# The prologue of a decoder layer: transfers of the first batch's parts on two queues each, products of ones on TensorE, and an earlier turn of the first maxima rows

**Trace summary.** One profiled execution on the slowest core, in us unless ns is written; L12 is line 12 of the kernel. 1 busy time (PEld: TensorE's weight loads), 2 busy tenths in 40 slices (PEclk: granted clock), 3 DMA queues, 4 the chain that ended last, 5 costly groups with the idle time before them and its releaser, 6 DMA issues.

```text
span 1501.8 us, 47847 instructions
## 1 busy us (share of the span) xinstructions
PE 1415.6 (94%) x18578; PEld 933.3 (62%) x18578; DVE 969.3 (65%) x1679; ACT 859.7 (57%) x1966; POOL 392.7 (26%) x677
## 2 busy tenths in 40 slices
PE   7999999999999998999998998999999999999990
PEld 3344444544445454544443446888999999999980
DVE  6777788888888886788986963656333333333326
ACT  3477788877778776777866783333333333333320
POOL 1211121222222224221224212445422222222223
PEclk9799999999999999999999999999999999999995
DMA  5324232444344323322432234233422222222216
GB/s 162 89 67 147 69 86 86 129 118 128 112 114 137 98 69 111 86 79 72 138 93 90 76 105 130 57 76 89 94 44 37 37 41 39 37 37 37 39 23 227
DMA packets 112270, 131.55 MB, mean 88 GB/s; under 512 B 26064, under 2 KB 89824, under 8 KB 111920
## 3 DMA queue, kind: packets, MB, share of 16 engines
q1 hardware_dynamic: 95328, 103.25, 24.1%
q0 software_dynamic: 14000, 19.48, 7.5%
q10 hardware_dynamic: 2720, 5.77, 1.0%
HBM read 76.51 MB, written 51.94 MB: 86 GB/s over the span
## 4 chain that ended last, share of the span: by engine, by line
PE 82%; DVE 8%; DMA 4%; issue 4%; ACT 1%; another core or an unknown queue 1%; SPq 1%; POOL 0%; DVEq 0%; POOLq 0%; ACTq 0%
PE pa L1094 16%; PE pb L1106 15%; PE pa L874 14%; PE pb L874 13%; PE po L1041 12%; PE px L874 7%; DVE neg L1369 4%; PE px L867 2%; DMA attention_out<-space 1%; ACT w_sb L1181 1%; PE po L970 1%; DMA x<-space,y_tag 1%; PE px L945 1%; PE pb L867 1%
## 5 line engine op out<-in xcount | busy, mean ns | idle before, releaser
L1369 DVE TENSOR_REDUCE neg<-pa 128x1 f32<-128x1024 f32 x512 | 611.9, 1213 | 106.8 <-PE pa L874 80.2
L1181 ACT ACTIVATE w_sb<-pb 128x512 f32<-128x512 f32 x996 | 589.3, 598 | 159.0 <-PE pb L874 118.4
L874 PE MATMUL pb<-w_sb 99*32 99x512 bf16 x3984 | 397.8, 383 | 14.5 <-ACT w_sb L1181 9.8
L874 PE MATMUL pa<-w_sb 96*32 96x512 bf16 (+1 forms) x4208 | 330.0, 386 | 9.8 <-DVE neg L1369 9.5
L1299 ACT ACTIVATE space<-pa,b1T_sb 128x128 f32<-128x128 f32 x568 | 154.4, 382 | 318.7 <-PE pa L1094 314.6
L1041 PE MATMUL po<-w_sb,space 128*32 128x256 f32 x4048 | 311.9, 380 | 0.2
L1094 PE MATMUL pa<-xgT,attn_t 128*128 128x128 f32 x2272 | 269.0, 275 | 1.5 <-DVE attn_t L1671 1.5
L1094 PEld LDWEIGHTS pa<-xgT,attn_t 128*128 128x128 f32 x2272 | 266.1, 192 | 6.3 <-issue 1.8
L1106 PE MATMUL pb<-w_sb,space 128*128 x1136 | 260.8, 380 | 0.4 <-DMA w_sb<-w 0.4
L1106 PEld LDWEIGHTS pb<-w_sb,space 128*128 128x128 f32 x1136 | 209.6, 191 | 25.6 <-issue 0.7
L823 POOL DMA_INDIRECT x<-space,y_tag x71 | 116.0, 1633 | 353.9 <-DVE space L1736 288.8
(11 more groups left out here) (215 smaller groups left out, 990.4 us busy)
## 6 DMA issues: line engine op xcount, KB each, us to landing
xg<-x_by_expert SPq DMA_DIRECT2D x71, 130.0 KB
w_sb<-w SPq DMA_DIRECT2D x17, 512.0 KB, 5.2
attention_out<-space SPq DMA_DIRECT2D x64, 128.0 KB
q_parts<-w_sb SPq DMA_DIRECT2D x48, 128.0 KB
w_sb<-q_parts SPq DMA_DIRECT2D x64, 96.0 KB, 2.5
w_sb<-k_parts SPq DMA_DIRECT2D x64, 96.0 KB, 2.9
w_sb<-w SPq DMA_DIRECT2D x6, 1024.0 KB, 9.1
k_parts<-w_sb SPq DMA_DIRECT2D x45, 128.0 KB
```

What stands on the lines that cost most here:

```text
L874: mm = pe.matmul(out[at:end], lhsT[:, at:end], rhs, start=start, stop=stop, tile_position=(0, at))
L1181: act.activation(ex_of(n)[:, half * HALF:(half + 1) * HALF], score_bank(n, half), ACT.Exp, scale=SCALE).then_inc(e_done, 1)
L1369: dve.tensor_reduce(neg[i % 2][:, t:t + 1], pa[n % 2][:, :], AX.X, ALU.max, negate=True).then_inc(max_done, 1)
```

**Starting point.**

| | before |
|---|---|
| time, median of 3 runs | 1505.44 us (1503.76 to 1506.39) |
| profiled execution, time | 1503.61 us |
| its span | 1501.8 us |
| TensorE busy | 1415.6 us, 94% of the span |
| VectorE busy | 969.3 us, 65% |
| ScalarE busy | 859.7 us, 57% |
| GpSimd busy | 392.7 us, 26% |
| chain that ended last: TensorE, VectorE, DMA, issue | 82%, 8%, 4%, 4% |

**Task.**

```python
def attention(x, w_q, w_k, w_v, w_o):          # x: (4, 1024, 256)
    q, k, v = (heads(x @ w.T) for w in (w_q, w_k, w_v))   # 16 heads of 16
    scores = einsum('bqhd,bkhd->bhqk', q, k) * 16 ** -0.5
    out = einsum('bhqk,bkhd->bqhd', softmax(scores), v)
    return concat(out) @ w_o.T

x = layernorm(x + attention(x, w_q, w_k, w_v, w_o))
x = layernorm(x + cross_attention(x, ctx))      # one head, 77 keys a batch
x = layernorm(x + experts(x))                   # top 2 of 8, relu, 256 -> 1024 -> 256
```

**Change tried.**

- The loads of x and of the weights of Q and K are issued by SyncE and ScalarE in turn, with a semaphore of their own for each weight; the first projection waits for one weight alone.
- The stores of the first batch's parts go out from SyncE (Q groups) and GpSimd (K groups); GpSimd issues the loads of the cross-attention behind its stores.
- For the first two heads SyncE loads the q parts and ScalarE the k parts, each behind the stores of its kind; ScalarE issues them between its last split and its first copy of V.
- TensorE runs 26 products of ones (128x128) ahead of its wait for x.
- VectorE turns the first head's maxima behind maxima tile 8 instead of 10 (counted from 0).

```diff
--- before.py
+++ after.py
@@ -337,7 +337,7 @@
         pY = [pb[i][:, 0:D] for i in range(2)]
 
 
-        w_in, v_in, x_in, x_next = sem("w_in"), sem("v_in"), [sem(f"x_in{c}") for c in range(2)], sem("x_next")
+        w_in, v_in, x_in, x_next = [sem(f"w_in_{n}") for n in "qk"], sem("v_in"), [sem(f"x_in{c}") for c in range(2)], sem("x_next")
         const_in, cross_in = sem("const_in"), sem("cross_in")
         first_out = [[sem(f"first_out_{n}{m}") for n in "qk"] for m in range(KD)]
         parts_out = [sem(f"parts_out_{n}") for n in "qk"]
@@ -402,6 +402,37 @@
 
         def load_w2(eng, e, f=slice(0, FT)):
             eng.dma_start(g.w2_sb[:, e, f], g.w2[e].rearrange("(f p) d -> p f d", p=P)[:, f]).then_inc(g.w2_in.sem, 16)
+
+        def store_parts(eng, b, i, source, landed):
+            c, m, which = group(b, i)
+            dram, rows = ((q_dram, Q_ROWS), (k_dram, K_ROWS))[which]
+            head = b * H + m * PER
+            for r, name in enumerate(rows):
+                eng.dma_start(dram[head:head + PER, HD * r:HD * (r + 1), c * HALF:(c + 1) * HALF],
+                              source[:, "hml".index(name), :]).then_inc(landed, 16)
+
+        def store_first(eng, i):
+            c, m, which = group(0, i)
+            eng.wait_ge(first_l, i + 1)
+            store_parts(eng, 0, i, first_part[i], first_out[m][which])
+
+        def load_parts(eng, i, which):
+
+            at = 0
+            for n in (3, 2, 1):
+                rows = slice(at, at + HD * n)
+                if which == 0:
+                    eng.dma_start(qs[i % RING][rows, :], q_dram[i, HD * (3 - n):3 * HD]).then_inc(loaded[i % RING], 16)
+                else:
+                    eng.dma_start(ks[i % RING][rows, :], k_dram[i, 0:HD * n]).then_inc(loaded[i % RING], 16)
+                at += HD * n
+
+        def load_first_x(eng, c, k):
+            eng.dma_start(x0[:, k, c * HALF:(c + 1) * HALF], g.xT[k * P:(k + 1) * P, c * HALF:(c + 1) * HALF]
+                          ).then_inc(x_in[c], 16)
+
+        def load_w_qk(eng, which):
+            eng.dma_start(w_qk[:, which], (g.wqT, g.wkT)[which].rearrange("(k p) n -> p k n", p=P)).then_inc(w_in[which], 16)
 
         W2_LOADS = NE + 1
         halves = [slice(i * FT // 2, (i + 1) * FT // 2) for i in range(2)]
@@ -449,21 +480,12 @@
             @block.sync
             def _(sp):
                 def store_group(b, i):
-                    c, m, which = group(b, i)
-                    dram, rows = ((q_dram, Q_ROWS), (k_dram, K_ROWS))[which]
-                    if b == 0:
-                        sp.wait_ge(first_l, i + 1)
-                        source, landed = first_part[i], first_out[m][which]
-                    else:
-                        n = nth(b, i)
-                        sp.wait_ge(l_done, n)
-                        if n > 2:
-                            sp.wait_ge(parts_out[which], 48 * ((n - 1) // 2))
-                        source, landed = part[:, which], parts_out[which]
-                    head = b * H + m * PER
-                    for r, name in enumerate(rows):
-                        sp.dma_start(dram[head:head + PER, HD * r:HD * (r + 1), c * HALF:(c + 1) * HALF],
-                                     source[:, "hml".index(name), :]).then_inc(landed, 16)
+                    n = nth(b, i)
+                    which = i % 2
+                    sp.wait_ge(l_done, n)
+                    if n > 2:
+                        sp.wait_ge(parts_out[which], 48 * ((n - 1) // 2))
+                    store_parts(sp, b, i, part[:, which], parts_out[which])
 
                 def load(i):
                     b, m = divmod(i // PER, KD)
@@ -476,12 +498,8 @@
                                 sp.wait_ge(first_out[m][which], 96)
                             else:
                                 sp.wait_ge(parts_out[which], 48 * (4 * (b - 1) + 3 + m))
-                    at = 0
-                    for n in (3, 2, 1):
-                        rows = slice(at, at + HD * n)
-                        sp.dma_start(qs[i % RING][rows, :], q_dram[i, HD * (3 - n):3 * HD]).then_inc(loaded[i % RING], 16)
-                        sp.dma_start(ks[i % RING][rows, :], k_dram[i, 0:HD * n]).then_inc(loaded[i % RING], 16)
-                        at += HD * n
+                    for which in range(2):
+                        load_parts(sp, i, which)
 
                 def store_neg(i):
                     sp.wait_ge(neg_t, i + 1)
@@ -563,19 +581,18 @@
                         settle(sp, g.settled_dma)
                     sp.dma_start(xg[tile % XS][:, :], g.xe_dram[bass.ds(row, P), :]).then_inc(xg_in[tile % XS], 16)
 
-                for which, w in enumerate((g.wqT, g.wkT)):
-                    sp.dma_start(w_qk[:, which], w.rearrange("(k p) n -> p k n", p=P)).then_inc(w_in, 16)
+                load_w_qk(sp, 0)
                 for c in range(2):
-                    for k in range(KD):
-                        sp.dma_start(x0[:, k, c * HALF:(c + 1) * HALF], g.xT[k * P:(k + 1) * P, c * HALF:(c + 1) * HALF]
-                                     ).then_inc(x_in[c], 16)
+                    load_first_x(sp, c, 0)
                 sp.dma_start(w_v[:, :, :], g.wvT.rearrange("(k p) n -> p k n", p=P)).then_inc(v_in, 16)
-                for i in range(4):
-                    store_group(0, i)
-                load(0)
-                load(1)
-                for i in range(4, GROUPS):
-                    store_group(0, i)
+                for i in range(0, 4, 2):
+                    store_first(sp, i)
+                sp.wait_ge(first_out[0][0], 96)
+                for i in range(2):
+                    load_parts(sp, i, 0)
+                for i in range(4, GROUPS, 2):
+                    store_first(sp, i)
+                sp.wait_ge(first_out[0][1], 96)
                 load(2)
                 load_x(0)
                 store_neg(0)
@@ -691,6 +708,8 @@
                 one = g.ones[:, :]
                 for c in range(2):
                     pool.wait_ge(x_in[c], 16 * KD)
+                for i in range(1, GROUPS, 2):
+                    store_first(pool, i)
                 pool.dma_start(c_x[:, :, :], g.ctxT.rearrange("(k p) n -> p k n", p=P)).then_inc(cross_in, 16)
                 for i, w in enumerate((g.cWk, g.cWqT, g.cWv)):
                     pool.dma_start(c_w[:, i], w.rearrange("(k p) n -> p k n", p=P)).then_inc(cross_in, 16)
@@ -1044,10 +1063,15 @@
                     if n % 2:
                         mm.then_inc(pv_done, 1)
 
-                pe.wait_ge(w_in, 32)
+
+                pe.wait_ge(set_up, 1)
+                for _ in range(26):
+                    whole(banks[1][:, 0:P], g.ones[:, :], g.ones[:, :], True, True)
                 pe.wait_ge(x_in[0], 16 * KD)
                 for i in range(GROUPS):
                     c, m, which = group(0, i)
+                    if i < 2:
+                        pe.wait_ge(w_in[which], 16)
                     if i == 2:
                         pe.wait_ge(x_in[1], 16 * KD)
                     if i >= 4:
@@ -1266,11 +1290,17 @@
                     if s == 7 and since == 0 and done >= 1:
                         gap_exp(done - 1)
 
+                load_first_x(act, 0, 1)
+                load_w_qk(act, 1)
+                load_first_x(act, 1, 1)
                 for i in range(GROUPS):
                     first_high(i)
                     if i:
                         first_middle(i - 1)
                 first_middle(GROUPS - 1)
+                act.wait_ge(first_out[0][1], 96)
+                for i in range(2):
+                    load_parts(act, i, 1)
                 for t in range(TB):
                     act.wait_ge(first_made, GROUPS + t + 1)
                     take_v(banks[t % 4], 0, t, first_v)
@@ -1692,7 +1722,7 @@
                 dve.memset(spare_rows, 0.0).then_inc(spare_set, 1)
                 for n in range(2 * LEAD):
                     maxima(n)
-                    if n == TB + 2:
+                    if n == TB:
                         turn_neg(0)
                 for p in range(PAIRS):
                     if p + LEAD < PAIRS:
```

**Estimate beforehand.** TensorE and the work feeding it were taken to bind. V delay +1.8 us less the 1.06 us wait gave +0.7, about +0.2 with projections 0.5 us earlier: no change, 1505.6 us, range 1502.4 to 1508.4 us.

**Effect.** Change in run time: +0.46%.

The kernel with the change takes 1513.17 us (median of 10 runs) beside 1505.44 us before. One of the ten runs took 1752.31 us at a mean granted clock of 0.80, where the others had 0.97 to 0.98; without it the ratio is 1.0046, 95% interval 1.0032 to 1.0059, so the kernel is slower by about 6.9 us (the medians lie 7.7 us apart). The forecast was 1505.6 us, no change, in a range of 1502.4 to 1508.4 us.

A forecast was written before the change was run, and what follows sets the result against it.

The forecast's parts named there:

- The ones were said to cost what they save: TensorE's prologue: ones need 6.1 us at full pace, start projections 2.6 us later; full pace saves roughly 2.7 us.
- the 0.5 us that the sum took for earlier projections: Prologue projections: ending 0.5 us earlier, within the 0.8 us give or take, brings the sum from +0.7 to about +0.2 us.
- That x would land earlier: Start of TensorE's projections: the ones end near 9.5 us, after x lands even at the old 6.86 us; buys nothing.
- ScalarE's issues were said to delay the last V products: Prologue: six k loads take 2.8 us ahead of ScalarE's V copies; score products for the maxima start 1.8 us later.
- The way to slower that was named: TensorE idles near 27 us for V copies, its pace halves, last four V products take 3.4 us more: 1509.3 us.
- The earlier turn was said to take away the 1.06 us: First head's maxima: turning two maxima sooner (2.4 us) removes TensorE's 1.06 us wait for maxima rows, and no more.
- That the change costs what it moves the pipeline's start, and nothing behind it: Whole kernel: the sum is the shift of the first exponential score product, 49.78 us before; the end moves as much.

**Why the prediction was wrong.**

The kernel became slower by 0.46% (interval 0.32% to 0.59%; the medians are 1513.17 us and 1505.44 us), where no change was forecast, 1505.6 us. There are two causes, and they add up within their intervals: ScalarE issues six loads ahead of its copies of V, about 4.4 us, and the products of ones lengthen TensorE's program, about 3 us. With the six loads given back to SyncE the kernel took 1508.58 us (ratio 1.0017, interval 1.0002 to 1.0032); with the ones left out as well, 1505.07 us (ratio 0.9997, interval 0.9987 to 1.0006), which is the time before the change. The rest of the change, stores on two queues, x on two queues and the earlier turn, is worth nothing that can be measured.

- **The ones were said to cost what they save, right for the projections.** They take 8.69 us, against 6.1 us forecast at full pace and about 2.5 us more for the half pace at their start. They end at 9.74 us, and the projections stand at 13.02 us where they stood at 13.01; the 0.5 us that the sum took for earlier projections had no row behind it and did not come. That x would land earlier was said to be worth nothing; it did not even do so: the parts of x that the first product needs had landed at 7.05 us, against 6.72 us before.
- **ScalarE's issues were said to delay the last V products (tiles of V's projection, four of eight) by 1.8 us: the mechanism was right, the term was mis-sized.** The first score product for the maxima came 5.6 us later. The term was 2.8 us for six issues at a pitch of 0.46 us. ScalarE first waited 0.74 us for the k stores to land (25.48 to 26.22 us), and its issues took 4.15 us, the last two 1.12 and 1.14 us instead of 0.44. At that time GpSimd was issuing stores and the loads of the cross-attention, and the DMA engines' share rose to 0.90 between 28 and 30 us. That the crowding lengthened the two issues is argued from this; no run separated it, and with the same prologue and only the later loads in another order the six took 3.16 us and the first score product came 3.8 us later. On transfers from several engines the Trainium skill, page "DMA: Bandwidth & Descriptors", section "Issuing engines are not separate DMA queues", says that they all end on the same 16 DMA engines and that spreading them saves only the time of issuing. The trace agrees, since between 24 and 36 us three queues took 55.1%, 23.2% and 9.3% of the time of the same 16 engines; and here even the issuing time was not saved but moved to an engine with work to do.
- **The way to slower that was named came in part.** TensorE was idle for 3.91 us for want of the copies of V and then stood at a granted clock of 0.50, which is its level of 1.2 GHz, from 30.5 to 33.9 us. The last four V products took 5.2 us instead of 3.45, 1.8 us more; 3.4 us had been named, for all of them at half pace. (The 1509.3 us named with it do not come out of its terms: 1505.6 and 3.4 us make 1509.0 us.)
- **The earlier turn was said to take away the 1.06 us that TensorE waited for the first maxima rows, right.** That wait is gone. In sum ScalarE's first exponential came at 54.90 us instead of 50.53, 4.4 us later, where 0.2 to 0.7 us were expected.
- **That the change costs what it moves the pipeline's start, and nothing behind it, was the step that failed altogether.** The ones' instructions stood at nothing in the sum. The shift, by which an instruction starts later than the same one before the change, grew from 4.4 us at the pipeline's start to 8.4 us at the end, in a stretch that the prologue does not touch. With the six loads given back the pipeline started 1.0 us earlier than before the change, and the kernel still took 0.17% longer. The cause is the ones: alone in the kernel before they cost 0.27% (1510.82 us, interval 0.15% to 0.39%), and 26 short products with as many instructions, which do hardly any work and end 3.4 us before x lands, cost 0.42% (1512.62 us, interval 0.27% to 0.56%). So the instructions cost, and not the work.
- **What the instructions do, by the traces.** TensorE's instructions come by DMA, 16 KB at a time, about every 7 us in the stream of heads, and a packet holds one DMA engine for 0.9 to 1.5 us, seldom longer (2.2 us at most). The packets go by TensorE's count of instructions, so 104 more at the start move all later packets against the heads' schedule, and here the packets moved onto transfers that small chains wait for. The store of the softmax reciprocals took 3.0 to 3.8 us instead of about 1.55 us at the second and third of eight places in each of six kernels with additional products (long or short), and in three without only at the fourth. TensorE waited for maxima rows near 131-138 us for 2.2 to 3.5 us in the six kernels with additional products, 1.0 to 1.3 us in the three without. That they cost by way of the packets rests on this pattern: over the nine kernels 20 of 72 of these stores were late, each of the 20 had a packet that began 0.9 to 1.1 us behind its issue, and none of the other 52 had one there. It is not shown for every wait. Another number of products, which would put the packets elsewhere, was not tried.
- **Part of that loss is clock.** Behind the longest of the waits for maxima rows, 3.5 us with the short products, TensorE stood at a granted clock of 0.51 from 135.6 to 139.0 us, and behind the wait of 2.6 us with the long ones at 1.00. Over all runs the mean granted clock was 0.9749 with the short products against 0.9765 in the kernel before beside them, and 0.9752 against 0.9763 with the long ones alone; on 1506 us that makes some 2.4 and 1.7 us (an estimate from these means). Much of the difference between the short products and the long ones in the traces arises there, at the wait near 131 us: the shift grew by 4.1 us with the short ones and by 1.6 us with the long. Near 576 us the clock makes a step of about 1 us by itself: in the six kernels with additional products TensorE stood at 0.50 in a stretch there (580.0 to 583.4 us in the kernel after) and in the three without at 1.00, with waits of TensorE of 3.2 to 3.9 us in sum in the 20 us around it in all nine; why it fell in the one and not in the other is not shown. How the rest of the loss divides among the waits stays open.
- **That the order of the loads in the pipeline (three q, then three k) costs time was a theory formed after the result, and it fell.** The kernel before with that order took 1506.53 us beside 1506.78 us.

**What to carry to other kernels.**

An issue of a transfer is work of the engine that issues it: put loads on an engine only where it has nothing to do that a bottleneck waits for, and size the issue from a stretch with as much traffic, not from an empty one (0.44 us became up to 1.14 us here). Instructions added to the longest program were not free here even where their time was: they moved every later instruction packet, so after such an edit read the landing times of the small stores and loads on the chain across the whole trace, not only in the stretch that was edited. A gain of 1 us at the start of a long pipeline should be followed to the next wait that something else ends (here the wait for maxima rows near 131 us) before it is counted at the end.

**What the runs showed that was not expected.**

- The fetching of instructions is traffic like any other: 150 packets of 16 KB before, 151 with 104 more instructions on TensorE, and a store of 32 KB with such a packet about 1 us behind its issue took 3.0 to 3.8 us instead of about 1.55 us, though the packet uses one of 16 DMA engines.
- SyncE's issues are lengthened too: in the kernel after and with the k loads given back, the first load of q behind 15 stores of 128 KB took 1.35 and 1.68 us to issue, with an instruction packet in flight at 130.6 and 124.2 us; in the kernel before, without one, 0.32 us. With the short products it was one of the 15 stores instead, 2.00 us with a packet at 126.7 us, where the median of them is 0.45 us.
- A wait of TensorE can cost more than its length: with the short products the wait near 131 us grew by 2.5 us and the shift by 4.1 us, as the granted clock fell to 0.51 behind it.
